# Edge pass of a graph layer: VectorE adds a tile's sums before it weighs the next rows, instead of after

**Profile.** The page is one execution under the profiler, slowest core; times in us unless marked ns, Lnnn a source line. Parts: engine busy times, 40 slices in busy tenths (PEclk is TensorE's granted clock), DMA queues, the critical chain, the costliest instruction groups (busy, mean ns, idle before and its releaser), DMA issues. The chain is left out here.

```text
span 2509.7 us, 57350 instructions
## 1 busy us (share of the span) xinstructions
PE 2147.1 (86%) x12949; PEld 1707.6 (68%) x12950; DVE 1775.8 (71%) x3745; ACT 1311.9 (52%) x3517; POOL 1249.1 (50%) x1418
## 2 busy tenths in 40 slices
PE   0297767999899989998899897878999999999994
PEld 0265535666666666666666665467999999999993
DVE  4688968999899989999899897783444444444441
ACT  0165636676677766776677676533334334334331
POOL 3022017777777777777677671153333333343341
PEclk9999888999999999999999999889999999999997
DMA  8234038777777777777677772971222222222224
GB/s 219 68 141 142 4 129 242 225 226 228 216 229 225 220 213 209 223 226 223 197 222 229 234 222 61 309 245 30 37 38 35 37 38 35 37 36 37 37 37 116
DMA packets 231482, 368.84 MB, mean 147 GB/s; under 512 B 48204, under 2 KB 177608, under 8 KB 230819
## 3 DMA queue, kind: packets, MB, share of 16 engines
q0 software_dynamic: 64912, 161.90, 26.4%
q1 hardware_dynamic: 158551, 195.25, 25.0%
q10 hardware_dynamic: 7788, 9.19, 1.3%
HBM read 310.65 MB, written 61.96 MB: 148 GB/s over the span
## 5 line engine op out<-in xcount | busy, mean ns | idle before, releaser
L757 POOL DMA_INDIRECT rows<-h_rows,row_idx x880 | 839.1, 954 | 307.3 <-issue 275.5
L930 PE MATMUL ps_sum<-weighted,onehot_f 128*128 128x264 f32 x1760 | 445.2, 396 | 0.3
L1960 PE MATMUL e_ps_ht<-e_rows_t,w_now 128*128 128x128 f32 x3360 | 394.3, 276 | 0.0
L915 PE MATMUL ps_hd<-hd,onehot 128*128 128x264 bf16 x2640 | 378.9, 281 | 11.2 <-DMA hd<-hd_part_rows 5.3
L1960 PEld LDWEIGHTS e_ps_ht<-e_rows_t,w_now 128*128 128x128 f32 x3360 | 385.4, 193 | 0.1
L930 PEld LDWEIGHTS ps_sum<-weighted,onehot_f 128*128 128x128 f32 x1760 | 317.7, 191 | 91.3 <-ACT arena L832 43.1
L1969 PE MATMUL e_ps_y<-arena,hidden_t 128*128 x1680 | 379.8, 379 | 0.0
L1924 POOL DMA_INDIRECT node_out<-e_out,node_row x105 | 168.9, 1608 | 391.2 <-DVE e_out L2073 374.5
L782 ACT ACTIVATE enc<-ps_enc 128x512 f32<-128x512 f32 x440 | 261.2, 594 | 179.5 <-PE ps_enc L902 178.2
L1969 PEld LDWEIGHTS e_ps_y<-arena,hidden_t 128*128 128x128 f32 x1680 | 311.3, 190 | 38.0
L1019 DVE TENSOR_TENSOR prod<-enc,ps_hd 128x528 f32<-128x528 f32 x440 | 289.3, 696 | 25.0 <-PE ps_hd L915 23.3
(11 more groups left out here) (368 smaller groups left out, 2872.5 us busy)
## 6 DMA issues: line engine op xcount, KB each, us to landing
hd<-hd_part_rows SPq DMA_DIRECT2D x440, 198.0 KB
loc_row<-local_rows SPq DMA_DIRECT2D x110, 256.0 KB
w_raw<-in_W SPq DMA_DIRECT2D x16, 1024.0 KB
rows<-h_rows,row_idx POOLq DMA_INDIRECT x880
hd_part_rows<-h_parts SPq DMA_DIRECT2D x49, 198.0 KB, 2.0
h_rows<-h_row SPq DMA_DIRECT2D x49, 136.0 KB, 1.7
base_rows<-base_ring SPq DMA_DIRECT2D x49, 128.0 KB, 1.7
g_base<-base_rows SPq DMA_DIRECT2D x7, 896.0 KB
```

The source lines that it names most:

```text
L757: pool.indirect_dma_start(rows[s][:, v, :], None, k.h_rows[:, :], bass.IndirectOffsetOnAxis(ap=src_idx[s][:, v:v + 1], axis=0)).then_inc(r ...
L915: last = nc.tensor.matmul(ps_hd[:, 2 * (p % 2) + v, 0:ROW], onehot[half][:, c:c + P], hd[p % 4][:, i * ROW:(i + 1) * ROW], start=i == 0, s ...
L930: last = nc.tensor.matmul(ps_sum[p % 2][:, 0:ROW], onehot_f[:, b, :], weighted[:, b, :], start=v == 0, stop=v == 1 and p % 2 == 0)
L1960: last = nc.tensor.matmul(ps_ht[n][:, m * P:(m + 1) * P], w1[s][:, 2 * a + n, m * P:(m + 1) * P], rows_t[s][:, a * P:(a + 1) * P], start=a ...
```

**Timings so far.**

| | before |
|---|---|
| time, median of 3 | 2510.48 us (2509.55 to 2510.61) |
| profiled execution, time / span | 2511.46 us / 2509.7 us |
| granted TensorE clock, mean | 0.966 |
| PE (matmul) busy | 2147.1 us, 86% |
| DVE busy | 1775.8 us, 71% |
| ACT busy | 1311.9 us, 52% |
| POOL busy | 1249.1 us, 50% |

**Computes.**

```python
# graph attention over 100000 edges sorted by dst, 6250 nodes, 8 heads of 32
h = (x @ W.T).reshape(n, H, D)
h_src, h_dst = h[src], h[dst]
alpha = einsum('ehd,hd->eh', h_src, a_src) + einsum('ehd,hd->eh', h_dst, a_dst)
enc = relu(edge_attr @ edge_W.T + edge_b).reshape(-1, H, D)
alpha = alpha + sum(enc * h_dst, axis=-1)
alpha = where(alpha >= 0, alpha, 0.2 * alpha)
ex = exp(alpha - segment_max(alpha, dst)[dst])
attn = ex / maximum(segment_sum(ex, dst)[dst], 1e-10)
out = segment_sum(h_src * attn[..., None], dst) + bias
# a linear attention over all nodes and a top-2 mixture of 8 experts follow
```

**Change tried.** In each quarter of a batch VectorE's program issues the accumulate of the quarter before first and the weigh after it. Nothing else moves, and every wait stays with its instruction.

```diff
                 for q in range(4):
                     if old and q % 2 == 0:
                         tiles = node_tiles(dve, k, n - 2, q // 2)
-                    if old:
-                        weigh(n - 2, q, s2)
                     if q == 0 and older:
                         accumulate(n - 3, 6, before[2])
                     if q > 0 and old:
                         accumulate(n - 2, 2 * (q - 1), (first if q == 2 else tiles)[(2 * (q - 1)) % 4])
+                    if old:
+                        weigh(n - 2, q, s2)
                     if new and q == 1:
                         one_hot(n, 1)
                     for b in range(2):
```

**Estimate beforehand.** The prediction took VectorE and TensorE, both nearly unbroken in a 20.74 us batch, as the bound, GpSimd close behind at 20.0 us. About 0.25 us won in each of 55 batches, about 14 us, gave 2497 us (2482 to 2509).

**After the run.** The edit saved 0.72% of the run time.

The kernel with the change takes 2494.26 us (median of 4 runs, 2491.26 to 2494.39) against 2510.55 us before on the same chip (2509.55 to 2512.33): ratio 0.9928, 95% interval 0.9916 to 0.9941, so 0.7% faster. The profiled execution had a granted clock of 0.959, but two others with 0.966 and 0.964 took the same 2494 us, so the clock does not explain the difference.

What follows compares the result with a forecast made beforehand.

Steps and rivals of the forecast that it cites:

- 14 us from the batches: Whole loop: 0.15 to 0.35 us won of a batch, say 0.25, times 55 batches, about 14 us.
- About 0.6 us of the 0.94 is won: Last quarter: TensorE's join no longer waits 0.94 us for the addition, but collecting must await the weighing; about 0.6 us won.
- VectorE's idle time ahead of the first weighing: First quarter: exponents are turned back early and the addition fills VectorE's idle 0.38 us, its only gain.
- The fade's wait for ScalarE's copy: VectorE ahead of the fade: part of the idle time gained comes back in this wait, 29.2 us over the stretch before.
- This costs little: TensorE's logits transpose and visit ends wait for weighings ending 0.42 us later; VectorE reaches the following products with 0.5 us spare.
- the slower case with 2520 us or more: Second and third quarters: 0.42 us delay reaches VectorE's products through TensorE; 2542 us at worst, 2520 half absorbed; slower 0.09.
- GpSimd caps it near that size: GpSimd's sixteen gathers, about 20.0 us a batch plus extra gaps, cap the gain near 0.25 us a batch, about 14 us.
- the sum: Steady batch: the gains less what comes back, 0.15 to 0.35 us, say 0.25, times 55 batches.

**Why the prediction was right, and where a step of it was not.**

- **The main cause.** The gain comes from the last quarter's swap alone: with only that one the kernel took 2488.66 us against 2511.40 us (0.9906); with only the first quarter's 2509.26 us (0.9992), with only the second and third 2512.49 us (1.0005). In the last quarter the collecting started 0.89 us after VectorE ended its weighing and addition; now it starts after 0.23 us. This matters because that hand-over lies on a ring, which takes as long as a batch: the fade (VectorE's rescaling, once in a batch, of the accumulator's sums to the new maximum); VectorE's work from there to the last quarter's weighing and addition (13.8 us); on TensorE the collecting of the weighed rows, the turning back of the exponents, the next batch's first fetches and the join of the accumulator into the sums; ScalarE's copy of the joined sums back to the accumulator; and the next fade, which needs that copy.
- **Direction and size held.** 2497 us (2482 to 2509) was predicted; 2494.26 us was measured. The prediction said 14 us from the batches; the 49 steady batches gave 14.6 us. Part of that closeness is luck, as the steps below show.
- **"About 0.6 us of the 0.94 is won", of the join's wait for the addition in the last quarter, held**: in the two batches compared the collecting started 0.66 us sooner. The Trainium skill, "PSUM — Partial Sum Buffer", section "Engine vs sequencer instructions", says that matmuls start and complete in program order. The trace agrees: before, the collecting stood behind the waiting join until 1001.24 us, 1.2 us after its rows were weighed (1000.01).
- **The step that failed: the gain as VectorE's idle time ahead of the first weighing.** The prediction said that VectorE gains just the 0.38 us there, which the addition fills, less what comes back in the fade's wait. With the first quarter's swap alone that wait vanishes and the time stays (0.9992): the second product waits 0.19 us instead, and the fade still starts with ScalarE's copy. The idle time was slack. The size came out by luck: the ring's net gain, 0.66 us less 0.37 us that TensorE's next fetches gave back, is also 0.3 us.
- **The fade's wait for ScalarE's copy was read as a deduction; it was the ring's closing link.** It stayed at 31.0 us (29.2 before), because the copy came earlier by as much as VectorE did. With the fade put behind VectorE's sums of the products, in the kernel before and with the old order everywhere, 30.8 us fell away (0.9879), more than the change brings.
- **What was not foreseen.** The next batch's first fetch came to wait for VectorE's one-hot rows, 17.7 us over 44 waits, 0.40 us each: there the 0.37 us went back. With these rows made ahead of the sums of the products the changed kernel took 2485.43 us, 0.9895 instead of 0.9928 of the time before.
- **"This costs little", of the later weighings in the second and third quarters, held while products are made**: 1014.0 us of steady intervals with these swaps alone, 1014.3 us before. In the last batches it failed: there the addition waits 1.43 us for TensorE's sums with the weighing behind it, and 27.2 us became 30.1 us. TensorE's transpose of the logits and its visit ends did wait longer for the later weighing (23.0 and 8.3 us became 36.2 and 23.2 us), but the slower case with 2520 us or more did not come.
- **"GpSimd caps it near that size" was wrong in size.** With the fade moved a batch took 20.06 us with the same sixteen gathers, so 20.35 us is not their limit. There GpSimd left no gap above 0.33 us between two gathers in 40 of the 42 steady batches ahead of the end of SyncE's loop (in 28 of 42 before), so it had little to spare; whether its gathers or VectorE's work sets the 20.06 us stays open.
- **Left out of the sum: what happens at the loop's jumps, and the last batches.** The four batches that hold one of the three jumps, or the wait for a transfer as SyncE leaves its loop, fell from 108.9 to 102.3 us. The last batches lost 2.9 us and the rest of the kernel 1.0 us: 14.6 + 6.6 - 2.9 - 1.0 gives the 17.3 us by which the span shrank. The traces of the three kernels with the last quarter swapped and nothing else moved read 102.3 to 103.6 us, of those without that swap and with the fade in place 107.2 to 110.1 us. TensorE stands still for less at the jumps, 13.0 us instead of 16.5 us over the three; the cause stays open.
- The Trainium skill, "Perfetto Trace Analysis", section "Optimization Strategies", advises, when the matmul engine idles for others, to optimise the engines that block the critical path. The runs agree as to the critical path and show that idle time alone does not tell it: the joins' 55.1 us of waiting looked like such time, but cutting it to 40.3 us in the middle quarters gained nothing, and leaving 43.3 us of it while the fade moved gained 30.8 us.

**What to carry to other kernels.**

Where several engines pass work around in a steady loop, find the ring: start from a wait that every turn has, follow what released it back until you meet the same instruction again, and add the pieces; they must give the period (here 13.8 + 6.8 us = 20.6 us). A swap inside an engine's program is worth what it takes from that ring, until another chain of waits is as long; filling an idle gap off the ring only moved the gap here.

An order that is free in the steady part can cost in the last turns, where the work that hid it is missing; put an instruction whose inputs are ready ahead of one that waits.

**What the runs showed of the hardware that was not expected.**

A VectorE instruction that does not need the one before it started 0.08 us before that one's recorded end (the one-hot rows at 1007.77, behind products that end at 1007.85), and one that needs it started about 0.04 us after (the sums at 1051.80, behind products that end at 1051.76). So the mere order of two instructions behind the products saved VectorE 0.12 us a batch (1.23 us against 1.35 us from the products' start).

VectorE's one-hot rows and GpSimd's gathers took longer where they met in certain positions. In all eight traces, one-hot rows that began 0.50 to 0.60 us after a gather took 0.59 to 0.69 us instead of 0.48 us. A gather that began 0.11 to 0.25 us after one-hot rows took 1.05 to 1.19 us instead of 0.95 us. So the length of a batch can depend on how the work of two engines happens to lie in time: with the one-hot rows made ahead of the sums, 13 of 49 batches took 20.3 us instead of 20.1 us. No run was made to find the reason.
